# Two orders moved in a pipelined perceiver layer: TensorE's wait for the spread keys, and GpSimd's root of the second norm

### Which function is being tuned?

```python
x = x + _L0_xattn_ref(ctx_1024, _layernorm(x), mask, ...)      # scores, softmax, values, @ Wout, layernorm
x = x + _L0_attn_ref(_layernorm(x), Wq, bq, Wk, bk, ...)       # the second norm, then q, k, v and self scores
x = x + _L0_ffn_ref(_layernorm(x), clip_x, clip_down, w_gate, w_up, w_down)
```

### What was edited?

In the plan `WINDOW`, the wait for the spread keys (with the waits for the value blocks and the sum of the pair before) stands in its step behind the values and the jobs at +0.25 instead of ahead of the values; the folding product of step 1.5 and the self scores follow. For `WHOLE` its place stays. And GpSimd's root of the second norm goes from step 11 to step 10: there it stands behind the halving of the context rows (L896 to L906), and ahead of step 11's low half of the probabilities (L867).

```diff
--- before.py
+++ after.py
@@ -184,7 +184,7 @@
     ODD=dict(T=[0], MAX=[2.5, 3, 3, 3.5, 4, 4, 4.5, 5], MT=6), AHEAD=[15.5],
     NEXT=dict(QP=[0, 0.5], QC=[1.5, 6.5], QL=[8.5, 9.5]),
     EVEN=dict(T=[7.5], MAX=[10.5, 11, 11, 11.5, 12, 12, 12.5, 13], MT=14.25), XV={2: (0, 4)},
-    RDEN=(3, 7), MOVE=11, ST1=[4, 4, 6, 6], YN=[7, 7], XB=8, ST2=8, M0=9, P0=9, X1=10, X1B=20, M1=10, P1=11,
+    RDEN=(3, 7), MOVE=11, ST1=[4, 4, 6, 6], YN=[7, 7], XB=8, ST2=8, M0=9, P0=9, X1=10, X1B=20, M1=10, P1=10,
     XH=12, XHT=13, XHT_OUT=13, QKV=14, QKV_OUT=14, VBLK=15, KEXP=15.5, SC=17, ALIBI=[18, 20], SMAX=21, SHIFT=23, EXP=24,
     PT=[24, 25], PT_OUT=[24, 25], PV=26, CX=27, CXT=28, CXT_OUT=28, WO=29, X2=30, P2=31.5))
 
@@ -1666,12 +1666,15 @@
                         b = i * 2 + k
                         scores(plan, i, k, t)
                         prep(plan, i, last, s)
-                        background(plan, i, since, s, before_self_scores)
+                        if plan is WHOLE:
+                            background(plan, i, since, s, before_self_scores)
                         if t >= LAG:
                             values(plan, i, k, t - LAG)
                         elif since or k == 1:
                             values(plan, i - 1 + k, 1 - k, t - LAG + plan.STEPS)
                         prep(plan, i, last, s + 0.25)
+                        if plan is WINDOW:
+                            background(plan, i, since, s, before_self_scores)
                         prep(plan, i, last, s + 0.5)
                         background(plan, i, since, s, tail)
                         if since < 2:
```

### What does the profiler show before the change?

The page is one execution under the profiler, slowest core; times in us unless marked ns, Lnnn a source line. Parts: engine busy times, 40 slices in busy tenths (PEclk is TensorE's granted clock), DMA queues, the critical chain, the costliest instruction groups (busy, mean ns, idle before and its releaser), DMA issues.

```text
span 810.8 us, 22755 instructions
## 1 busy us (share of the span) xinstructions
PE 751.5 (93%) x7122; PEld 418.6 (52%) x7122; DVE 559.9 (69%) x1399; ACT 609.7 (75%) x1086; POOL 545.3 (67%) x745
## 2 busy tenths in 40 slices
PE   5598999999999999999999999999999999899766
PEld 3344544556464555545554655555555546455423
DVE  5776776666666767666666667676766666586677
ACT  5479788887868687888878696868788887865262
POOL 4366676686867768686868677686868686766122
PEclk9799999999999999999999999999999999999797
DMA  5303322121222202121212212121212121110001
GB/s 178 79 6 93 78 75 73 43 61 56 57 60 56 58 17 63 45 71 42 63 52 58 58 55 62 32 58 32 71 45 72 40 60 56 47 43 19 4 1 53
DMA packets 95820, 44.42 MB, mean 55 GB/s; under 512 B 66500, under 2 KB 87848, under 8 KB 95656
## 3 DMA queue, kind: packets, MB, share of 16 engines
q1 hardware_dynamic: 95728, 43.93, 19.5%
q10 hardware_dynamic: 56, 0.05, 0.0%
HBM read 24.20 MB, written 3.34 MB: 34 GB/s over the span
## 4 chain that ended last, share of the span: by engine, by line
PE 65%; DVE 14%; issue 10%; ACT 5%; POOL 3%; DMA 1%; DVEq 1%; ACTq 0%; SPq 0%; POOLq 0%
PE bank L1496 14%; PE bank L1576 7%; PE bank L1459 6%; PE bank L1463 5%; PE bank L1461 5%; PE bank L1414 4%; PE bank L1593 3%; DVE mx L1940 3%; PE bank L1431 3%; PE bank L1611 2%; PE bank L1390 2%; DVE qkl_l L1936 2%; PE bank L1430 2%; PE bank L1648 1%; ACT qkl_h L1118 1%
## 5 line engine op out<-in xcount | busy, mean ns | idle before, releaser
L867 POOL TENSOR_TENSOR p<-arena,p 128x512 f16<-128x512 f32 x256 | 297.9, 1169 | 133.0 <-ACT arena L1137 131.9
L1146 ACT ACTIVATE p<-bank,maskbias 128x512 f16<-128x512 f32 x224 | 155.2, 693 | 103.5 <-PE bank L1463 101.5
L1496 PE MATMUL bank<-p,xv 128*128 128x512 f16 (+1 forms) x768 | 182.3, 380 | 5.3 <-POOL arena L915 3.7
L1940 DVE TENSOR_REDUCE mx<-bank 128x1 f32<-128x464 f32 x256 | 154.0, 632 | 17.8 <-PE bank L1431 16.1
L1137 ACT ACTIVATE arena<-bank,maskbias 128x512 f32<-128x512 f32 x224 | 155.0, 692 | 0.0
L1496 PEld LDWEIGHTS bank<-p,xv 128*128 128x128 f16 (+1 forms) x768 | 58.2, 97 | 74.5 <-issue 25.6
L1936 DVE TENSOR_TENSOR qkl_l<-bank,qkl_h 128x512 f16<-128x512 f32 x64 | 41.1, 686 | 68.9 <-ACT qkl_h L1118 68.8
L1459 PE MATMUL bank<-qkc_h,xtT_h 128*128 128x512 f16 (+1 forms) x256 | 86.5, 389 | 0.0
L1463 PE MATMUL bank<-qkc_h,xtT_l 128*128 128x512 f16 (+1 forms) x256 | 85.0, 379 | 0.0
L1461 PE MATMUL bank<-qkc_l,xtT_h 128*128 128x512 f16 (+1 forms) x256 | 85.0, 379 | 0.0
L1431 PE MATMUL bank<-xtT_h,qkc_h 128*128 128x400 f16 x256 | 83.4, 338 | 0.0
(11 more groups left out here) (283 smaller groups left out, 1576.0 us busy)
## 6 DMA issues: line engine op xcount, KB each, us to landing
arena<-den_dram SPq DMA_DIRECT2D x62, 128.0 KB, 3.2
qkc_h<-arena SPq DMA_DIRECT2D x30, 256.0 KB, 2.4
qkc_l<-arena SPq DMA_DIRECT2D x30, 256.0 KB, 2.5
raw<-in_ctx SPq DMA_DIRECT2D x32, 192.0 KB, 2.4
lt<-lt_dram SPq DMA_DIRECT2D x60, 32.0 KB, 2.1
arena<-in_L_xattn_Wkv SPq DMA_DIRECT2D x1, 1024.0 KB, 7.8
raw<-in_ctx SPq DMA_DIRECT2D x64, 8.0 KB, 2.0
ltT_dram<-x_all SPq DMA_DIRECT2D x4, 256.0 KB, 2.8
```

Source lines behind the costliest of these rows:

```text
L867: g.tensor_tensor(p_halves[0:r, slot, 1, :], p_all[0:r, (plan.halves_made(0, k, t) - 1) % 2, :], p_halves[0:r, slot, 0, :], ALU.subtract). ...
L1146: a.activation(p_halves[0:r, slot, 0, :], sbank[t % SRING][0:r, :], ACT.Exp, bias=bias)
L1496: op = mm(bk[:, :], halves_of[at, row, :], p_halves[at, slot, prob, :], start=tile < 2 and n == 0, stop=last and n == 2)
L1940: v.tensor_reduce(mx[:, hq_tile, part:part + 1], bk[:, 0:width], AX.X, ALU.max).then_inc(s_jobs_taken, 1)
```

### What were the times without the change?

| | |
|---|---|
| time, median of 3 runs | 812.42 us (810.31 to 812.51) |
| profiled execution's own time | 812.56 us |
| its span | 810.8 us |
| busy share: TensorE, ScalarE, VectorE, GpSimd | 93%, 75%, 69%, 67% |
| one pair in the middle of the run | about 44.3 us |
| TensorE busy between 346 and 390 us | 43.20 of 44.00 us |
| GpSimd L924, add epsilon (32 times) | mean 219 ns |
| GpSimd L926, the root (32 times) | mean 552 ns |
| GpSimd L915, spread the keys (15 times) | mean 1901 ns |

### Did it help?

The kernel needs nearly the same time, 0.43% less.

| | before | after |
|---|---|---|
| time, median of 13 runs each | 811.14 us (810.08 to 813.05) | 807.87 us (806.53 to 809.81) |
| profiled execution's own time | 812.56 us | 807.87 us |
| its span | 810.8 us | 806.1 us |
| one pair, mean of the seven passes from about 390 to 700 us | 44.30 us | 44.03 us |
| last pass (from the last spreading of the keys but one to the last) | 37.45 us | 38.17 us |

The ratio is 0.9957, with a 95% interval of 0.9947 to 0.9968: the change takes 0.43% off, 3.5 us (0.0043 x 811.1).

What follows compares the result with a forecast made beforehand. TensorE was taken to bound the loop, busy 43.2 of 44 us. The moved wait was to keep under 1 us, the root to give nothing: 812.4 less about 0.4 is 812.0 us, range 809.6 to 813.6 us.

Steps and rivals of the forecast that it cites:

- the start of the sum: The kernel before, taken at 812.4 us, from which about 0.4 us was subtracted.
- the part that was said to give and cost nothing: GpSimd's root one step sooner: goes into GpSimd's idle 1.00 us, not wholly; 0.8 us of slack stays, no gain or cost.
- That TensorE bounds the loop: Middle of the run: TensorE busy 43.2 of 44 us, so only time taken from its own stream counts.
- the one on the norm: Second norm on VectorE: uses the root at 383.04, between maxima, and did not wait for it; moving the root gives nothing.
- The step on the moved wait: Wait ahead of the values: at most 3.7 us, nearly all lost at the folding product; 0 to 0.05 us a pair stays.
- way to a faster end: Folding product not held by VectorE in most pairs, 3.7 us kept: 808.7 us; faster by over 0.3% had chance 0.2.
- GpSimd's own side: Low half of step 10 starts at about 381.3 instead of 380.66; TensorE loads at 383.26, so 0.8 us of slack stays.
- The way to a slower end: Late variance: root delays the low half, values wait 0.2 us a pair, about 815.5 us; slower by over 0.3%: 0.12.

### Why was the prediction wrong?

It said no change, 812.0 us; the kernel became 0.43% faster (ratio 0.9957, 0.9947 to 0.9968), 807.87 us beside 811.14 us. Of the 4.1 us between 812.0 and 807.87, 1.3 us is the start of the sum: it took the 812.4 us of three runs of the kernel before, and thirteen gave 811.14.

The main cause of the gain is the part that was said to give and cost nothing: GpSimd's root one step sooner. With the root moved alone a pair took 44.11 us instead of 44.30, and the time was 0.9977 of before. The wait for the spread keys, moved alone, gave 44.20 us a pair and 0.9985. Both together give 44.03 us.

- That TensorE bounds the loop, and that only time out of its own stream counts, was right. All that was gained is two of its waits of 0.1 to 0.2 us in a pair.
- The step that failed is the one on the norm: VectorE "did not wait" for the root, so moving it gives nothing. It is true that it did not wait for the root. With the root early, and a small GpSimd instruction in its old place, the root was ready 1.8 us before VectorE began, and the subtraction still took 0.71 us. But the subtraction was held all the same, by the GpSimd instruction that was in work at the time. The row itself showed it: 0.76 us for 128x128 elements, where the same line takes 0.35 us at 756.17 us of the trace of before, where nothing of GpSimd is beside it. In the kernel before it ends 0.08 us after GpSimd's low half of the probabilities, in the kernel after 0.09 us, with the small instruction 0.08 us. When it reads PSUM instead of SBUF it takes 0.40 us with the same low half in work beside it. Moving the root shortened GpSimd's idle time from 1.00 to 0.81 us and let that low half end 0.2 us sooner in respect to VectorE. The maxima behind the subtraction came 0.2 us sooner, and TensorE waits for these: 5.1 us in 16 places before, 1.9 us in 2 places after. The term was 0; it measured 0.19 us a pair.
- The step on the moved wait misread the rows. It took the folding product behind the values to be held by VectorE's second split of the queries in the kernel before, and the 0.24 us from that split's end to the weight load for the time of that release, so that nothing could be gained. But the load stood 0.75 us behind the values' start, just as at the second folding product of the pass, for which the trace shows no wait. It was the values, and the wait for the keys ahead of them, that set its time. With the wait moved, the values started 0.27 us sooner and the folding product 0.12 us sooner; only then did the split hold it, and the load stood 0.13 us behind the split's end. So VectorE does take back part of the gain, as forecast, but not nearly all. The term was 0 to 0.05 us a pair; with the wait moved alone it measured 0.10. The forecast's way to a faster end had the first half right (the folding product was not held by VectorE in most pairs) and the second wrong (that the whole 3.7 us would then be kept).
- GpSimd's own side was right in the middle of the loop: the low half of step 10 starts 0.6 us later in respect to the variance, and TensorE loads it about 0.8 us behind its end, so it does not wait. The forecast asked only who waits for GpSimd's results, and not what runs beside them, above all beside the next low half.
- The way to a slower end is in the kernel, but in one pass only. In the last pass VectorE has the feed-forward weights to quantise and the variance comes late; GpSimd then waits 3.73 us for it at step 10, with the low half behind it, and TensorE waits 2.35 us for that low half. The last pass is 0.7 us longer in the kernel after, and 2.2 us with the root alone.

The Trainium skill states the rule in "SBUF — State Buffer", section "Who interferes with whom": VectorE, in the modes that use two ports, and GpSimd take one pair of SBUF ports as an exclusive lock, whichever comes second is blocked until the other's instruction is through, and `tensor_scalar` is among the instructions that can be in such a mode when its operands allow. This case's traces agree, with the subtraction's ends 0.08 to 0.09 us behind GpSimd's and with 0.40 us from PSUM; the mode itself stands in no row.

### What carries over to other kernels?

An instruction that takes longer in the loop than the same line does elsewhere in the trace can be held by something that no list of waits shows: compare the durations of one line before calling it "not waiting". When work on GpSimd is moved, look at which VectorE instructions run beside it, and who waits for those. And a releaser named in a row is the last event before a start, not always its cause: look at another place where the same two instructions follow each other with no wait, and see whether the distance is any shorter there.

### What did the runs show of the hardware?

- The 128x128 subtraction on VectorE, the same instruction in the same loop, took 0.76, 0.71, 0.57 or 0.35 us by what GpSimd had in work beside it, and 1.17 us in the last pass, where in the kernel after it began 0.07 us behind the start of a low half of 1.16 us. The trace books the time as busy, with no idle time and no releaser.
- In the last pass, after the 2.35 us in which TensorE waited, the kernel with the root alone ran at a lower granted clock, and the kernel after did not. These are windows of TensorE in the kernel with the root alone: busy time, the granted clock as a share of full speed, DMA share, GB/s.

```profile
728.00:731.00 3.00, 1.48 (x12) 1.00 0.00 0
731.00:734.00 3.00, 2.16 (x8) 0.57 0.02 1
734.00:737.00 3.00, 3.00 (x16) 0.86 0.02 5
```

Three values matmuls took 1.46 us there and 0.82 us in the kernel after, behind the same wait of 2.35 us; in the latter the granted clock was 1.00 in each of these windows. The kernel with the root early and a small instruction in its old place shows the lower clock too (0.55 and 0.88 in the two windows from 733 us on). A mean of 0.57 is a mix of 1.2 and 2.4 GHz. An estimate from the two windows is 3 x 0.43 + 3 x 0.14 = 1.7 us of full speed lost, some of it while TensorE still waited (until 731.84), so the clock can be most of the 1.45 us between the two last passes (39.62 and 38.17 us). Why the one kernel kept the upper level, 2.4 GHz, was not tried.
